# Two-layer transformer kernel: product with V in halves, maxima and keys in another DMA order, last layer in a new written order

## The chip, the cores and the metric

One Trainium2 chip, one of its cores. The metric is the time of one execution on the device in microseconds (us), the median of several runs; lower is better. Engines run their own instruction streams and meet at semaphores: PE (TensorE, matmul), ACT (ScalarE), DVE (VectorE), POOL (GpSimd) and SP, which here only issues DMAs.

## The reference, cut to what matters

Input: 1024 tokens of 512 values, fp32. Two layers, each an attention-like part and a feed-forward part, each on a normalised x and added to x.

```python
x = x + (LN(x) @ (block-masked W0).T + bias)              # 512 x 512
x = x + (silu(LN(x) @ W1.T) * (LN(x) @ W3.T)) @ W2.T      # 4-bit weights, hidden size 1376
h = LN(x)                                                 # attention: 32 heads of 16, 8 key/value heads
q, k, v = bitnet_linear(h, ...)                           # x @ sign(W).T * (mean|W| * scale), then nan_to_num:
                                                          # nan -> 0, +inf -> 1e6, -inf -> -1e6
a = softmax(q @ k.T / sqrt(16)) @ v                       # 1024 x 1024 scores for each of 32 heads
x = x + bitnet_linear(a, ...)                             # again with nan_to_num
r = softmax(LN(x) @ gate.T)                               # 8 experts
x = x + ((LN(x) * (r @ in_scale)) @ sign(W).T) * (r @ out_scale) + bias
```

## The kernel before, in words

All data of the attention stays on the chip. The host only lays arrays out. fp32 products that need accuracy are split into a high and a low part (fp32r), names ending in H and L.

**Attention.** The work is cut into 16 units (UNITS = CH x KVH): a unit is 512 queries (one of two chunks) of one key/value head and its four query heads (REP = 4). Two units make a pair. In a unit there are eight steps s, one for 128 keys each. A step, written in `attend` of the tensor block, does for unit U:

- `cols(j)`, j = 0 to 3 (`score_cols`, L1555): the scores of 128 keys (output partitions) against the 512 queries of query head j, for step s + 1, into a PSUM bank of three (KEYBANKS, chosen by `key_turn`); `key_bank_free` waits for the exp that last read the bank. The stationary operand has 50 rows: 48 rows are three terms of a split product and two rows carry the negative maximum, as high and low part.
- `rows(e, c)` (`score_rows`, L1536): the scores of 128 queries against all 1024 keys, for the coming unit, into two pairs of banks. They serve only for the row maximum that DVE takes (`row_max`, L1165, one of 128 x 1024 for each 128 queries of a head: 16 a unit, MAXT). They run AHEAD = 8 maxima ahead of the attention, so 24 stand before unit 0.
- `weigh` (L1568): the product with V for step s: for each query head a stationary 128 x 32 block (VS: 16 values and ones, which give the denominators) against PR, the exps (128 keys x 512 queries), fp32 in two passes, four heads in four column tiles of 32, so 8 matmuls, all added in PSUM bank 6.

Query heads and row scores lie in two lanes of 64 partitions, so that one `cols` and one `rows` matmul run side by side; "pair" in the text means such two. ACT takes the exp of each score block (L864) into PR and, once a unit, copies bank 6 to OT (L871) and the transposed maxima to MT (L802). PE transposes the negated maxima (`maxima`, L1545) at step CHAIN = 5.

**DMAs of the attention**, all in SP's queue, whose order is written by hand: `load_maxima` (L392) takes MT into the two rows of QS; `load_qs` (L387) takes the split queries of one unit; `collect` (L401, L403) moves a unit's numerators to NUM and denominators to DC; `publish` (L409, L412) writes the reciprocals of a pair (DVE, `inverse`, L1189) to DRAM and fetches them spread over 16 rows each into DEN. `ahead` joins the maxima for the next unit and the queries for the one after next. `load_ks` loads the keys of all eight heads in six DMAs of 512 KB; heads 0 and 1 have copies of their own (KF, KN).

**Queries of later units** are made finite by two engines: POOL (`next_q`) copies YQ to YC, makes two clamps (L582, L583) and their sum; DVE (`which_finite`, L1178; `keep_finite`, L1182) marks the finite values and copies them over; ACT and POOL split the result.

**The scale of the output product** needs mean|Wo|: four fp32 products ONES x RAWO[k] (L1741) between the row scores n = 16 to 22, added in PSUM.

**Last layer.** The tail works tile by tile (t = 0 to 7, 128 tokens). Its stages for t: `output` (L1578), `scaled` (L1228), `made_finite` (`finite`: L1138, L1139, L1142, L1144, L1146), `add_output` (L1236 to L1242, residual and statistics), `norm4` on POOL (L489, L621), `normal_x`, `turn_x`, `columns_x`, `logits` (L1639), `logit_max`, `exps`, `turn_route`, `route_high`, `route_low`, `channel_scales`, `scaled_input`, `high_z`, `low_z`, `last_layer` (L1669), `scaled_result` (L1288), `add_residual` (L638). In what order these stand on each engine is written out by hand, in one list for each engine; tiles 0 to 3 start during the last two units (`between`).

The first 275 us hold layer 0 and the projections; of these only a wait on two constants is touched.

## Time and profile before

| | us |
|---|---|
| median of 3 runs | 731.75 |
| lowest, highest | 731.02, 736.79 |
| profiled execution, its own time | 734.32 |
| its span in the profile | 732.4 |
| mean granted TensorE clock of it | 0.956 of full |

The profile is of one execution. Its span runs from the first to the last record; the rest of its own time lies around it. Times in rows are microseconds from the span's start, unless marked as mean ns. PEld is PE's weight load. A row of a group ends with the idle time of the engine before such instructions and what ended it.

### The profile page before, as it was taken

The page shows a single profiled execution, that of the slowest core. Times are in us where ns is not written, and L with a number is a line of the kernel's source. Part 1 is how long each engine was busy: PE and PEld are TensorE (multiplying, and loading weights), DVE is VectorE, ACT ScalarE, POOL GpSimd, SP SyncE. Part 2 cuts the span into 40 slices and gives each one's busy share as a digit, 9 for nine tenths or more (in the row PEclk, how much of TensorE's full clock was granted, in tenths as well). Part 3 has the DMA queues.
Part 4 walks back from the last instruction along what each step waited for, and adds up shares of the span by engine and source line. Part 5 has one row for each costly group of instructions (what it writes and reads, how often), then busy time and mean ns, then how long its engine had stood idle before and what let it go on. Part 6 is the DMA issues. An engine that isn't in the chain of part 4 may idle for free.

```text
span 732.4 us, 10328 instructions
## 1 busy us (share of the span) xinstructions
PE 668.0 (91%) x3580; PEld 391.9 (54%) x3580; DVE 588.4 (80%) x799; ACT 387.5 (53%) x736; POOL 183.4 (25%) x179
## 2 busy tenths in 40 slices
PE   2897999999999997999999999999999999899786
PEld 2785888778888883333333333333333333345565
DVE  6899777428767788779999999999999998763984
ACT  2341332102331243078878788888878888474242
POOL 2524232103221133012040130404022030130564
PEclk9999999999999996699999999999999999997969
DMA  8613443103000239801111101111110110000002
GB/s 312 148 31 84 130 116 108 63 1 115 29 1 1 70 83 166 95 22 35 31 47 27 43 9 43 33 31 47 27 43 11 45 31 10 16 17 1 0 30 86
DMA packets 23687, 41.01 MB, mean 56 GB/s; under 512 B 7488, under 2 KB 8832, under 8 KB 23128
## 3 DMA queue, kind: packets, MB, share of 16 engines
q1 hardware_dynamic: 23640, 40.40, 21.9%
q8 instruction: 28, 0.46, 0.3%
q14 instruction: 19, 0.16, 0.1%
HBM read 25.42 MB, written 2.22 MB: 38 GB/s over the span
## 4 chain that ended last, share of the span: by engine, by line
PE 54%; DVE 20%; ACT 10%; issue 9%; DMA 3%; POOL 3%; SPq 0%; POOLq 0%; DVEq 0%; ACTq 0%
PE PS L1568 15%; PE PS L1555 14%; ACT sb_PR L864 8%; PE PS L1404 5%; PE PS L1405 5%; PE PS L1406 5%; DVE sb_MX L1165 4%; PE PS L1512 3%; PE PS L1536 2%; DVE sb_XN L987 2%; DMA sb_QS<-sb_MT 2%; DVE sb_N L1032 1%; DVE sb_HF L1085 1%; DVE sb_UU L1079 1%; ACT sb_HH L736 1%
## 5 line engine op out<-in xcount | busy, mean ns | idle before, releaser
L1165 DVE TENSOR_REDUCE sb_MX<-PS 128x1 f32<-128x1024 f32 x256 | 300.6, 1217 | 36.3 <-PE PS L1536 35.7
L864 ACT ACTIVATE sb_PR<-PS 128x512 f32<-128x512 f32 x512 | 265.8, 605 | 61.5 <-PE PS L1555 60.7
L1536 PE MATMUL PS<-sb_KS,sb_QS 48*128 48x512 f32 x448 | 172.9, 463 | 0.6
L1555 PE MATMUL PS<-sb_QS,sb_KS 50*128 50x512 f32 x448 | 158.9, 444 | 16.0 <-ACT sb_PR L864 4.3
L1555 PEld LDWEIGHTS PS<-sb_QS,sb_KS 50*128 50x128 f32 x448 | 71.7, 184 | 135.9 <-ACT sb_PR L864 111.9
L1568 PE MATMUL PS<-sb_PR,sb_VS 128*32 128x512 f32 x1024 | 138.6, 614 | 1.7 <-ACT sb_OT L871 0.6
L1536 PEld LDWEIGHTS PS<-sb_KS,sb_QS 48*128 48x128 f32 x448 | 73.6, 184 | 7.5 <-DVE sb_MX L1165 2.9
L1404 PE MATMUL PS<-sb_XNH,sb_WH 128*128 128x512 f32 x176 | 69.7, 396 | 2.5 <-DVE sb_XNL L997 1.6
L1405 PE MATMUL PS<-sb_XNL,sb_WH 128*128 128x512 f32 x176 | 69.1, 393 | 0.0
L1406 PE MATMUL PS<-sb_XNH,sb_WL 128*128 128x512 f32 x176 | 69.0, 392 | 0.0
L489 POOL TENSOR_TENSOR sb_RSTD<-sb_MV,sb_NHALF 128x1 f32<-128x1 f32 (+2 forms) x26 | 15.3, 589 | 112.5 <-DVE sb_MV L1242 41.4
L724 ACT ACTIVATE sb_W2H<-sb_W2F 128x512 fp32r<-128x512 f32 x11 | 6.9, 632 | 64.7 <-DVE sb_W2F L1041 38.0
L501 POOL TENSOR_TENSOR sb_WL<-sb_WF,sb_WH 128x1024 fp32r<-128x1024 f32 x11 | 26.3, 2392 | 56.2 <-ACT sb_WH L691 56.2
L1568 PEld LDWEIGHTS PS<-sb_PR,sb_VS 128*32 128x32 f32 x1024 | 20.9, 108 | 36.1 <-ACT sb_PR L864 21.0
L1404 PEld LDWEIGHTS PS<-sb_XNH,sb_WH 128*128 128x128 f32 x176 | 33.3, 189 | 10.4 <-DVE sb_XNL L997 2.0
L561 POOL TENSOR_TENSOR sb_ONF<-sb_NUM,sb_DEN 128x512 f32 (+2 forms) x8 | 10.3, 1282 | 109.6 <-DMA sb_DEN<-inv 109.6
L1088 DVE TENSOR_TENSOR sb_HL<-sb_HF,sb_HH 128x512 fp32r<-128x512 f32 x22 | 25.1, 1141 | 15.4 <-ACT sb_HH L736 15.4
L1406 PEld LDWEIGHTS PS<-sb_XNH,sb_WL 128*128 128x128 f32 x176 | 33.5, 190 | 7.1
L1405 PEld LDWEIGHTS PS<-sb_XNL,sb_WH 128*128 128x128 f32 x176 | 33.5, 190 | 6.8
L1404 PE MATMUL PS<-sb_W2H,sb_HH 128*128 128x512 f32 x88 | 35.0, 397 | 1.2 <-DVE sb_HL L1088 1.2
L1406 PE MATMUL PS<-sb_W2H,sb_HL 128*128 128x512 f32 x88 | 34.4, 390 | 0.0
L1405 PE MATMUL PS<-sb_W2L,sb_HH 128*128 128x512 f32 x88 | 34.3, 389 | 0.0
(195 smaller groups left out, 999.8 us busy)
## 6 DMA issues: line engine op xcount, KB each, us to landing
sb_QS<-sb_QP SPq DMA_DIRECT2D x96, 64.0 KB, 2.2
sb_P<-in_p SPq DMA_DIRECT2D x22, 256.0 KB, 2.8
sb_S<-in_s SPq DMA_DIRECT2D x22, 256.0 KB, 4.1
sb_KS<-sb_KP SPq DMA_DIRECT2D x6, 512.0 KB, 18.3
sb_S<-in_s SPq DMA_DIRECT2D x44, 64.0 KB, 2.2
sb_X<-in_x SPq DMA_DIRECT2D x4, 512.0 KB, 8.9
out<-sb_ZO SPq DMA_DIRECT2D x8, 256.0 KB, 2.0
sb_NUM<-sb_OT SPq DMA_DIRECT2D x60, 32.0 KB
```

The source lines that it names most:

```text
L489: pool.tensor_tensor(RSTD[:, sl], MV[:, sl, 1], NHALF[:, sl], ALU.pow).then_inc(sem("rstd_done"), 1)
L501: pool.tensor_tensor(WL[:, par], WF[:].rearrange("p (w k) o -> p w k o", w=2), f32(WH[:, par]), ALU.subtract).then_inc(sem("wl_done"), 1)
L864: act.activation(PR[:, s % 2, j], PS[:, key_bank(key_turn(U, s, j))], ACT.Exp, scale=float(HD) ** -0.5).then_inc(sem("exp_done"), 1)
L1088: dve.tensor_tensor(HL[:, slot, DIM * c:DIM * c + DIM], HF[:, c], f32(HH[:, slot, DIM * c:DIM * c + DIM]), ALU.subtract).then_inc(sem("hl_ ...
L1165: dve.tensor_reduce(MX[:, par, i % LANES, i // LANES:i // LANES + 1], PS[:, b:b + 2], mybir.AxisListType.XY, ALU.max).then_inc(sem("max_do ...
L1404: pe.matmul(dst, stat[0], mov[0], start=first, stop=False)
L1405: pe.matmul(dst, stat[0], mov[1], start=False, stop=False)
L1406: return pe.matmul(dst, stat[1], mov[0], start=False, stop=last)
L1512: ins = pe.matmul(PS[:, bank], w, x[:, k, cs], start=(k == 0 and x is XNH), stop=(k == KT - 1 and x is XNL))
L1536: ins = pe.matmul(PS[:, b + c], QS[at:at + SROWS, slot, j, P * qt:P * qt + P], keys(n // MAXT if isinstance(n, int) else None, g)[at:at + ...
L1555: pe.matmul(PS[:, key_bank(turn)], keys(U, U & (KVH - 1))[at:at + MROWS, P * s:P * s + P], QS[at:at + MROWS, U & (RING - 1), HEAD_AT[j] // ...
L1568: ins = pe.matmul(PS[at:at + 32, 6], VS[:, par, s], PR[:, s % 2, j], start=(s == 0), stop=(s == TT - 1), tile_position=(0, at))
```

## The change

What it does:

- **Product with V.** In units 1 to 13, `weigh` is issued as two halves of 256 queries. The first stands after `cols(1)` (at s = 0 after `rows(1, 0)`), the second where the whole stood. ACT's copy of bank 6 moves from after the first exp of step 1 to after the last exp of step 0. Unit 0, 14 and 15 keep the whole product.
- **DMA order.** Keys are loaded head by head, each head in six small DMAs: 2 and 3 at the start, 4 and 5 behind the first maxima, 6 and 7 behind the queries of unit 0, 0 and 1 behind the queries of unit 1. `publish` is split, and the fetch of reciprocals stands behind the next maxima. In the last three units the maxima go before the publish.
- **Start.** The wait for the last projection moves from the first row score to n = 17. POOL adds the four parts of RAWO to one, and one product is left (after n = 20). The scores of unit 0 stand before the last row score.
- **Finite queries.** POOL makes the mark (y * 0 + 0, not 0 where y isn't finite); DVE writes the clamped values over the marked ones in two halves.
- **Last layer.** POOL clamps (`guard4`: min 1e6 then max -1e6, and the mark); DVE keeps one scalar_tensor_tensor and the predicated copy. The transposition of the last unit's maxima stands before the first output tile. The hand-written lists are replaced by others; the first part of `output` for tile 4 moves into the last unit.
- The two constants for the first transposes share one semaphore.

The diff, cut to its core:

```diff
-            def load_ks():
-                for r in range(NTERM):
-                    for a in range(LANES):
-                        at = LANE * a + HD * r
-                        sp.dma_start(f32(KS[at:at + HD]), f32(KP[:, K_PART[r]])).then_inc(sem("ks_loaded"), 16)
+            def keys(g):
+                sp.wait_ge(sem("ks_loaded"), (g or KVH) * KS_SEM - 2 * KS_SEM)
+                for g in (g, g + 1):
+                    load_group(KS[:, g], g, "ks_loaded")
...
             load_group(KN, 1, "kn_loaded")
-            load_ks()
...
+            for g in (2, 3):
+                load_group(KS[:, g], g, "ks_loaded")
+            sp.wait_ge(sem("qp_done"), 2)
+            load_qs(2, 0)
             sp.wait_ge(sem("mt_done"), 1)
             load_maxima(0, 0)
...
+            keys(4)
+            ahead(0, 0)
+            queries(0, 1, 0)
+            keys(6)
...
             for U in range(1, UNITS - 3):
                 collect(U - 1, (U - 1) % 2, (U - 1) // 2, ((U - 1) // 2 + 1) % 2)
                 if U % 2 == 0:
                     publish(U // 2 - 1, U // 2 % 2)
-                ahead(U, (U + 1) // 2 + 1, U % RING, True)
+                ahead(U, U % RING)
+                if U % 2 == 0:
+                    fetch(U // 2 - 1, U // 2 % 2)
+                queries(U, (U + 1) // 2 + 1, U % RING)
+                if U == 1:
+                    keys(0)
...
             collect(UNITS - 3, 1, PAIRS - 2, 1)
+            ahead(UNITS - 2, (UNITS - 2) % RING)
             publish(PAIRS - 2, 1)
-            ahead(UNITS - 2, PAIRS - 1, (UNITS - 2) % RING, False)
+            fetch(PAIRS - 2, 1)
...
+            pool.wait_ge(sem("abso_done"), 1)
+            for n, (a, b) in enumerate(((0, 1), (2, 3), (0, 2))):
+                if n == 2:
+                    pool.wait_ge(sem("abso_done"), 3)
+                pool.tensor_tensor(RAWO[:, a], RAWO[:, a], RAWO[:, b], ALU.add).then_inc(sem("abso_done"), 1)
             scaled_output()
...
+            def guard4(t):
+                pool.wait_ge(sem("eys_done"), t + 1)
+                if t >= 2:
+                    pool.wait_ge(sem("efinite_done"), t - 1)
+                pool.tensor_scalar(EYP[:, t % 2], EYS[:, t % 2], 1e6, -1e6, ALU.min, ALU.max).then_inc(sem("emarked"), 1)
+                pool.tensor_scalar(EMK[:, t % 2], EYS[:, t % 2], 0.0, 0.0, ALU.mult, ALU.add).then_inc(sem("emarked"), 1)
...
-                        if s == 1 and j == 0 and not first:
+                        if s == 0 and j == REP - 1 and not first:
 
                             act.wait_ge(sem("pv_done"), U * TT)
...
             def made_finite(t):
-                dve.wait_ge(sem("eys_done"), t + 1)
-                finite(EYS[:, t % 2], EYP[:, t % 2], EYN[:], EFIN[:], "efinite", t)
+                dve.wait_ge(sem("emarked"), t * 2 + 1)
+                dve.scalar_tensor_tensor(EYP[:, t % 2], EYS[:, t % 2], 0.0, EYP[:, t % 2], ALU.max, ALU.min).then_inc(
+                    sem("eguarded"), 1)
+                dve.wait_ge(sem("eguarded"), t + 1)
+                dve.wait_ge(sem("emarked"), t * 2 + 2)
+                dve.copy_predicated(EYS[:, t % 2], EMK[:, t % 2].bitcast(I32), EYP[:, t % 2]).then_inc(sem("efinite_done"), 1)
...
-            def weigh(U, par, s, first):
+            def weigh(U, par, s, first, blocks, b):
...
+                qs = slice(DIM // blocks * b, DIM // blocks * (b + 1))
                 for j in range(REP):
                     at = 32 * HEAD_AT[j]
-                    ins = pe.matmul(PS[at:at + 32, 6], VS[:, par, s], PR[:, s % 2, j], start=(s == 0),
-                                    stop=(s == TT - 1), tile_position=(0, at))
-                ins.then_inc(sem("pv_done"), 1)
+                    ins = pe.matmul(PS[at:at + 32, 6, qs], VS[:, par, s], PR[:, s % 2, j, qs],
+                                    start=(s == 0 and b == 0), stop=(s == TT - 1 and b == blocks - 1),
+                                    skip_group_check=blocks > 1, tile_position=(0, at))
+                if b == blocks - 1:
+                    ins.then_inc(sem("pv_done"), 1)
...
+                    blocks = 1 if first or left < 2 * MAXT else 2
                     cols(0)
                     rows(0, 0)
                     rows(0, 1)
                     cols(1)
+                    if blocks == 2 and s > 0:
+                        weigh(U, par, s, first, blocks, 0)
                     cols(2)
                     rows(1, 0)
+                    if blocks == 2 and s == 0:
+                        weigh(U, par, s, first, blocks, 0)
                     cols(3)
                     rows(1, 1)
-                    weigh(U, par, s, first)
+                    weigh(U, par, s, first, blocks, blocks - 1)
                     between(U, s)
 
-            pe.wait_ge(sem("ys_done"), len(PROJ))
             pe.wait_ge(sem("qs_loaded"), QS_SEM)
             pe.wait_ge(sem("kf_loaded"), KS_SEM)
             for n in range(MAXT + AHEAD):
+                if n == MAXT + AHEAD - 1:
+                    pe.wait_ge(sem("mt_done"), 1)
+                    pe.wait_ge(sem("ks_ones"), 16 * LANES * 3)
+                    for j in range(REP):
+                        score_cols(0, 0, j)
...
-                    ins = pe.matmul(PS[:, 6], ONES[:], RAWO[:, k], start=(k == 0), stop=(k == KT - 1))
...
+                if n == MAXT + 4:
+                    pe.wait_ge(sem("abso_done"), 4)
+                    pe.matmul(PS[:, 6], ONES[:], RAWO[:, 0], start=True, stop=True).then_inc(sem("abso_sums"), 1)
...
             def between(U, s):
                 if (U, s) == (UNITS - 2, 4):
+                    maxima(U + 1, 1)
                     output_early(0)
```

## Rows read from the trace of the kernel before

**Rows 1.** The page, part 1: busy time, share, instructions
```profile
PE 668.0 (91%) x3580; PEld 391.9 (54%) x3580; DVE 588.4 (80%) x799; ACT 387.5 (53%) x736; POOL 183.4 (25%) x179
```

**Rows 2.** Windows of a middle stretch and of the end
```profile
core 0: us, PE busy (x) PEld busy (x) DVE busy (x) ACT busy (x) POOL busy (x), PEclk, DMA share, GB/s
469.00:490.00 21.00, 20.07 (x130) 7.81 (x128) 19.52 (x20) 17.69 (x35) 1.57 (x2) 1.00 0.12 27
665.00:732.00 67.00, 52.70 (x258) 39.76 (x257) 45.30 (x84) 21.51 (x50) 29.27 (x27) 0.82 0.08 32
```

**Rows 3.** Timeline of one step (start, us, engine, line, tiles, count, idle before)
```profile
449.73 0.49 PE L1555 MATMUL PS<-sb_QS,sb_KS 50*128 50x512 f32 x1
...
450.07 0.39 PE L1555 MATMUL PS<-sb_QS,sb_KS 50*128 50x512 f32 x1
...
450.26 2.06 ACT L864 ACTIVATE sb_PR<-PS 128x512 f32<-128x512 f32 x4 [0.54 <-PE PS L1555]
...
450.30 1.11 PE L1555 MATMUL PS<-sb_QS,sb_KS 50*128 50x512 f32 x2
450.50 2.35 DVE L1165 TENSOR_REDUCE sb_MX<-PS 128x1 f32<-128x1024 f32 x2 [0.25 <-PE PS L1536]
450.91 0.18 PEld L1555 LDWEIGHTS PS<-sb_QS,sb_KS 50*128 50x128 f32 x1 [0.43 <-ACT sb_PR L864]
...
451.35 1.07 PE L1568 MATMUL PS<-sb_PR,sb_VS 128*32 128x512 f32 x8
...
452.34 0.50 PE L1555 MATMUL PS<-sb_QS,sb_KS 50*128 50x512 f32 x1
```

**Rows 4.** Timeline, POOL: the copies into VS after units 0 and 13
```profile
335.23 0.29 POOL L578 COPY sb_VS<-sb_V 128x128 f32 x1 [21.01 <-PE PS L1568]
...
612.20 0.30 POOL L578 COPY sb_VS<-sb_V 128x128 f32<-128x128 f32 x1 [17.94 <-PE PS L1568]
```

**Rows 5.** Timeline, PE: a product of 128 columns in column tiles
```profile
652.69 0.40 PE L1645 MATMUL PS<-sb_ID,sb_RE 128*32 128x128 f32 x6
...
653.02 0.66 PE L1629 MATMUL PS<-sb_ID,sb_XE 128*128 128x128 f32 x4
```

**Rows 6.** Groups of instructions by line, 341 to 597 us, DVE
```profile
L1182 DVE COPY_PREDICATED sb_YP<-sb_FIN,sb_YC 128x512 f32<-128x512 int32 x6 | 4.4, 735 | 0.0
...
L1189 DVE RECIPROCAL sb_RC<-sb_DC 128x32 f32<-128x32 f32 x6 | 2.1, 354 | 0.0
```

**Rows 7.** Chain that ended last: DMAs of the maxima (start, us, what)
```profile
302.18 8.39 DMA sb_QS<-sb_MT
...
371.64 3.59 DMA sb_QS<-sb_MT
...
635.60 2.79 DMA sb_QS<-sb_MT
```

**Rows 8.** Timeline, SP's queue after unit 1
```profile
352.80 3.76 SPq L387 DMA_DIRECT2D sb_QS<-sb_QP  x6
```

**Rows 9.** Timeline, PE: the first row of scores
```profile
276.24 0.74 PE L1536 MATMUL PS<-sb_KF,sb_QS 48*128 48x512 f32 x4 [0.78 <-ACT sb_YQ L768]
```

**Rows 10.** Groups of instructions by line, 290 to 312 us, PE
```profile
L1741 PE MATMUL PS<-sb_RAWO,sb_ONES 128*128 128x512 f32 x8 | 6.7, 932 | 0.0
```

**Rows 11.** Groups of instructions by line, 664 to 733 us, DVE
```profile
L1288 DVE SCALAR_TENSOR_TENSOR sb_ZO<-PS,sb_RM,sb_OS 128x512 f32<-128x512 f32 x8 | 6.0, 749 | 6.2 <-PE PS L1669 6.2
...
L1144 DVE TENSOR_TENSOR sb_EYP<-sb_EYP,sb_EYN 128x512 f32<-128x512 f32 x4 | 4.9, 1230 | 0.0
L1142 DVE TENSOR_SCALAR sb_EFIN<-sb_EYS 128x512 f32<-128x512 f32 x4 | 3.9, 974 | 0.0
...
L1139 DVE TENSOR_SCALAR sb_EYN<-sb_EYS 128x512 f32<-128x512 f32 x4 | 2.8, 690 | 0.0
...
L1138 DVE TENSOR_SCALAR sb_EYP<-sb_EYS 128x512 f32<-128x512 f32 x4 | 2.6, 661 | 0.0
```

**Rows 12.** Groups of instructions by line, 341 to 597 us, POOL
```profile
L582 POOL TENSOR_SCALAR sb_YP<-sb_YC 128x512 f32<-128x512 f32 x5 | 9.6, 1917 | 1.0 <-POOL sb_YC L587 1.0
...
L583 POOL TENSOR_SCALAR sb_YN<-sb_YC 128x512 f32<-128x512 f32 x5 | 3.3, 655 | 0.4
```

More of the change, by code:

```diff
@@ L410, in publish, with fetch @@
                     sem("inv_stored"), 16)
+            def fetch(pair, turn, heads=2 * REP):
+                back = INV[turn, 0:heads]
                 sp.wait_ge(sem("inv_stored"), 16 * pair + 16)
@@ L437, in _, with load_ones @@
                 load_group(KF, 0, "kf_loaded", (part,))
+            def load_ones(dst):
+                for a in range(LANES):
+                    at = LANE * a + SROWS
+                    sp.dma_start(f32(dst[at:at + MROWS - SROWS]).rearrange("p (x c) -> p x c", c=P),
+                                 ONES[0:2 * TT]).then_inc(sem("ks_ones"), 16)
+            load_ones(KF)
             load_qs(1, 1)
@@ L537, in _ @@
                 else:
-                    rest(u, u % 2, [KP[:, e, c] if kind == "k" else QP[:, e] for e in range(2)])
+                    rest(u, YP[:, u % 2], [KP[:, e, c] if kind == "k" else QP[:, e] for e in range(2)])
                     pool.wait_ge(sem("split_done"), u + 1)
@@ L553, in scaled_output @@
                 pool.tensor_tensor(SOB[:], SOB[:], OSC[:], ALU.mult).then_inc(sem("sob_done"), 1)
-                for name in ("ks_loaded", "kf_loaded", "kn_loaded"):
-                    pool.wait_ge(sem(name), KS_SEM)
-                pool.memset(CS[:], 0.0).then_inc(sem("cs_zero"), 1)
             def halves(pair, rows, turn, name, n):
@@ L607, in _ @@
                 halves_pair(i - 1, i & 1)
+            two_units(1)
+            pool.wait_ge(sem("kf_loaded"), KS_SEM)
+            pool.wait_ge(sem("kn_loaded"), KS_SEM)
+            pool.wait_ge(sem("ks_loaded"), KVH * KS_SEM)
+            pool.memset(CS[:], 0.0).then_inc(sem("cs_zero"), 1)
+            with pool.Fori(2, PAIRS - 1) as i:
+                two_units(i)
             pool.wait_ge(sem("css_high"), 1)
@@ L663, in _ @@
             add_residual(2)
+            add_biasf(3)
             add_residual(3)
+            add_biasf(4)
+            add_biasf(5)
             add_biasf(6)
+            add_residual(4)
+            add_residual(5)
             add_biasf(7)
-            for t in range(QT, TT):
-                add_residual(t)
+            add_residual(6)
+            add_residual(7)
         @block.scalar
@@ L769, in take, with high_part @@
                                    scale=SQK[:, col:col + 1]).then_inc(sem("ys_done"), 1)
[L771 to L772 removed]
+            def high_part(y, dst):
+                act.activation(dst, y, ACT.Copy).then_inc(sem("part_hi"), 1)
             for t in range(TT - 1):
@@ L1195, in maxima @@
                         inverse(pair, slice(0, P), turn)
-                    if s == 1 and q is not None:
-                        which_finite(q)
-                    if s == 3 and q is not None:
+                    if s == 4 and q is not None:
                         dve.wait_ge(sem("guarded"), q)
```

305 lines of the change are left out of this document (148 added, 157 removed).

## The prediction

> **What bounds the kernel now.** I read the page first: PE 91% busy, DVE 80%, ACT 53% [rows 1]. Busy PE is no proof, since ends of matmuls are modelled, so I went on by stage. Four stages matter: dense layers (0 to 275 us, which the change hardly touches), the first row maxima (275 to 316, row by row with little on ACT), sixteen attention units (to 665), and the last layers. In the middle of a unit DVE is busy 19.5 of 21 us, PE 20.1, ACT 17.7, at full clock [rows 2]: two engines near their ends. The timeline of one step shows the loop [rows 3]. PE starts the first key-score pair at 449.73; ACT can start on it at 450.26; the fourth pair needs the PSUM bank that this exp frees, so it starts only at 450.91; the product with V follows at 451.35 and holds PE to 452.34. That is 2.61 us, and the same again in every step. Within it ACT idles 0.54, DVE 0.25. The chain is score, exp, score, product, score. Over whole units: VS is overwritten at the end of unit 0 at 335.23 and at the end of unit 13 at 612.20, 276.97 us for 13 units, 21.3 each [rows 4].
>
> **The halved product.** PE's pieces of a step, from [rows 3]: first pair 0.34 to the next (450.07), each further pair 0.23 (450.30), last pair to the product 0.43 when it starts after a wait (450.91 to 451.35); 0.10 of this is the weight load that a pair in a row hides, so 0.33 without the wait. The product takes 0.99. Without waits a step is 0.34 + 0.23 + 0.23 + 0.33 + 0.99 = 2.12; the remaining 0.49 is the wait for the exp. The change puts half a product between the second and third pair, in that hole, which costs another change between pairs and product. Step after, with h for a half: 0.34 + 0.33 + h + 0.34 + 0.33 + h = 1.34 + 2h. What is h? The trace has no 256-column product. A 128-column one in column tiles took 0.33 from start to the next matmul [rows 5], the 512-column one 0.99: on a line between them 256 columns take 0.55. Bounds are 0.50 (half of 0.99) and 0.99 (halving saves nothing). I take 0.56: a step of 2.46. Does a wait come back? The fourth pair now starts at 0.34 + 0.33 + 0.56 + 0.34 = 1.57 after the first, and its exp is ready at 1.18 (450.91 - 449.73): no. The exps of step s that the early half needs end 0.35 into the step (fourth score out at 2.0, exp 0.52 each), and it starts at 0.67: no. DVE takes 2.36 for its two maxima, so only 0.10 is spare per step where 0.25 was. Into that must fit two halves of the predicated copy (half of 735 ns, say 0.4 each, every second unit), the reciprocal (0.35, every second unit) and the two small instructions of the negated maxima (at most another 0.35, every unit) [rows 6]. That is 0.7 to 1.2 per unit against 0.8 of slack; I add 0.3 per unit. Unit after: 8 x 2.46 + 0.2 for the transpose of the maxima + 0.1 for the change of unit (estimates; 8 x 2.61 leaves 0.4 a unit for both now) + 0.3 = 20.3, against 21.3: 1.0 us in each of units 1 to 13, 13 us. With h = 0.50 DVE sets the pace, 19.9 per unit, 18 us; with h = 0.64 the gain is nought.
>
> The trace shows what a change of shape costs here: 0.10 before the product and 0.11 in front of the pair after it. The Trainium skill, page TensorEngine Tiling (Array Packing), section Key Properties, says that changing the tiling mode, and not just the tile, drains the engine. By that rule the doubled number of changes is the price of this edit; the trace agrees that there is one.
>
> **Maxima in front.** The chain passes over the DMA of the maxima into QS three times: 8.39 us at 302, 3.59 at 371, 2.79 at 635 [rows 7]. The first stands behind the load of the keys of all heads; now 64 KB pieces for only two heads stand ahead of it, so 2.8 as at 635. The second stood behind a publish and SP's wait for its write to DRAM: 0.8 more in landing and some 1.7 in waiting (an estimate: one small transfer, less than the 2.79 for two), so 2.5 us of PE wait go (0 to 3.6). The third waited for a publish that waited for DVE; now the transposition comes before the first output tile and the load before the publish. PE stood still for the 2.79 and a little of the issue before it: 3 us go (0 to 4). What is late next there is the step's exps, which have slack. A price: keys for heads 0 and 1 are now 12 issues after the queries of unit 1. Six issues took 3.76 [rows 8], so SP is held 7.5 us at about 356 and the collection of unit 1's results, on which DVE's reciprocal (in unit 2, step 4) waits, comes late. SP had about 7 us idle there; at the faster pace I count a stall of 1.2 us (0 to 4), with the row maxima queued behind it on DVE and then PE's rows. The 36 further small loads have SP's idle time; PE's waits for later heads lie 10 us or more behind their loads.
>
> **Start of attention (275 to 316).** Scores start at 276.24 after a wait for the last projection's copy [rows 9]; that wait moves behind: 0.9 us. DVE loses one mark of finite values: 0.4. Four fp32 products ONES x RAWO, 6.7 us of PE in all, stand between row maxima [rows 10]; three go to three Pool additions, for which Pool has idle time. PE gains some 4.7, but part was hidden by the row maximum in progress: 2.7. The exps of unit 0 begin before the last row maximum: 0.5 to 1, but only because the maxima's DMA no longer ends late. Sum 4 us, bounds 2 and 7.
>
> **Last layer.** Each of eight tiles loses three of five DVE instructions; in the stretch after 664 these are two clamps (0.66 and 0.69), the mark (0.97), the addition (1.23) and the copy (0.74 by [rows 6]), 4.3 us a tile; a scalar_tensor_tensor (0.75) and the copy are left, 1.5 [rows 11]. For tiles 4 to 7 that is 11 us of DVE, which was busy 45.3 of the 67 us from 665 to 732 [rows 2]. But PE's idle time there is 67 - 52.7 = 14 us, of which the last result, addition and store keep 5; PE has a mean granted clock of 0.82, so spends part of the stretch at its 1.2 GHz level, and that need not go. I take 7 us, bounds -3 and 13. Pool's new pair costs 0.66 each if like the min-then-max row, 1.92 each if like the max-then-min row [rows 12]; the written order is min first, so I take 1.3 a tile, hidden by two or three DVE instructions put between. If they cost 1.9 each, 15 us more on Pool in the stretch where it adds bias and residual, and the gain is gone.
>
> Here the trace shows DVE's addition of two SBUF operands at 1.23 in the mean, while the one whose first operand is in PSUM and which does more work takes 0.75 [rows 11]. The Trainium skill, page SBUF — State Buffer, on the shared port pair, calls it an exclusive lock held for the whole instruction, which fits these two rows: more Pool work would take back part of DVE's gain, since the new DVE instruction reads two operands too. That belongs to rival (b), not to the sum.
>
> Edits at nothing: the joined semaphore of BLK and ID; Pool's extra mark in next_q (0.7 to 1.9 us by [rows 12], every second unit; Pool is busy 1.6 us in 21 in [rows 2] and then waits for ACT); ACT's copy of OT one step earlier (ACT has 0.4 a step); the moved memset of CS and its loads.
>
> **Sum.** -13 - 2.5 - 3 + 1.2 - 4 - 7 = -28.3. The profiled execution took 734.3 (span 732.4), so 706; it lies 2.6 above the median 731.75 of the runs, so 703.5.
>
> **Rivals.** (a) *Two half products cost two whole ones' overhead* (slower). If h is 0.72, a step is 2.78, +0.17 over 104 steps = +18 against -15 elsewhere; the whole kernel breaks even near 0.70. At h = 0.80: 2.94, +34, so about 750. For it: each half needs its own eight weight loads and a change of shape. Against it: the 128-column row at 0.33. Chance 7%. (b) *DVE or nothing new bounds the units and the tail returns nothing*: h near 0.6, so -5 in the units; -4 at the start and -4.3 for the maxima net of the stall; the tail +2, because Pool's clamps stand before DVE and block its two-operand additions: -11, about 720. For it: the addition at 1.23. Against it: DVE loses three instructions that suffer in the same way. 20%. (c) *The change does its half only*: maxima were hidden anyway and PE's gain at the start goes into DVE, but units gain 13 and the tail 7: 709; near the forecast, counted into it. (d) *More*: h = 0.50 (-18) and the tail at 13: 703.5 - 5 - 6 = 692.5. 12%. Forecast with (c): 61%.
>
> **How the numbers follow.** The range reaches from (d), rounded to 690, to a little beyond (b), 724, since of the unknown costs h alone spans 18 us. A measurement can tell about 1% (7 us). Faster by over 1%: forecast, (d), nearly all of (b), 0.88; within 1% 0.05; slower by over 1%: (a), 0.07.
>
> **What would show it.** Steps in units 1 to 13 of 2.4 to 2.5 us, with DVE's idle before row maxima under 0.1 and no PE wait for the first exp; VS copies 20.3 apart. Halves of 0.55. The first key scores 4 us earlier. No wait of PE for the maxima at units 2 and 15; one DVE wait of about 1 us for DC in unit 2. Pool's clamps at 0.66 and PE's idle time after 665 well under 14 us. Wrong if halves take over 0.64, if DVE waits for Pool's guards, or if PE stays at the low clock for longer in the last 60 us.

## The result, and the profile after

The changed kernel took 713.39 us in the median of 4 runs (707.68 to 716.15), the kernel before beside it 731.9 (731.02 to 736.79, 4 runs): a ratio of 0.9724, 95% interval 0.9649 to 0.9798. The profiled executions took 716.15 and 734.32, with spans of 714.4 and 732.4: 18.0 us less, where the sum forecast 28.3. Here and below, ratios and their intervals leave out runs more than 1.5% above the fastest of their kernel, while medians and ranges have every run; where the two disagree, the ratio is the fairer comparison.

The page of the changed kernel: busy times, TensorE's granted clock in 40 slices of 18 us, and the group of the products with V. (Line numbers in rows of after are those of the changed file: L1599 are the key scores, formerly L1555, L1580 the row scores, L1614 the products with V, L1213 the row maxima.)

```profile
PE 671.4 (94%) x4406; PEld 388.5 (54%) x4406; DVE 575.2 (81%) x775; ACT 396.0 (55%) x736; POOL 206.4 (29%) x205
...
PEclk9999999999999998558987999999999999999989
...
L1614 PE MATMUL PS<-sb_PR,sb_VS 128*32 128x256 f32 (+1 forms) x1856 | 165.4, 429 | 0.1
```

PE is busier than before [rows 1], yet the kernel is faster: the share of busy time tells nothing by itself. What matters is the clock line. It has one dip at the start of attention and a second (an 8 and a 7 among nines) near 375 us. The windows, with columns as in [rows 2], give both their size.

```profile
300.00:325.00 25.00, 24.56 (x85) 9.48 (x84) 15.97 (x17) 11.52 (x22) 2.77 (x2) 0.50 0.11 32
365.00:385.00 20.00, 17.77 (x117) 6.30 (x113) 11.99 (x13) 10.94 (x22) 5.16 (x7) 0.66 0.19 46
469.00:490.00 21.00, 21.00 (x201) 8.08 (x201) 20.36 (x22) 18.72 (x37) 5.88 (x6) 1.00 0.11 26
624.00:665.00 41.00, 36.76 (x230) 18.78 (x222) 21.52 (x46) 24.43 (x54) 18.59 (x20) 0.96 0.05 15
665.00:714.00 49.00, 42.18 (x217) 31.72 (x216) 36.33 (x67) 19.99 (x47) 35.86 (x34) 0.86 0.12 44
```

The middle stretch (469 to 490) is now full on PE, and DVE has 20.4 of 21, at full clock. The timeline of PE for one step there has the form that the prediction worked out:

```profile
430.31 0.49 PE L1599 MATMUL PS<-sb_QS,sb_KS 50*128 50x512 f32 x1
...
430.64 0.39 PE L1599 MATMUL PS<-sb_QS,sb_KS 50*128 50x512 f32 x1
...
430.97 0.64 PE L1614 MATMUL PS<-sb_PR,sb_VS 128*32 128x256 f32 x8
...
431.54 0.49 PE L1599 MATMUL PS<-sb_QS,sb_KS 50*128 50x512 f32 x1
...
432.20 0.64 PE L1614 MATMUL PS<-sb_PR,sb_VS 128*32 128x256 f32 x8
...
432.77 0.49 PE L1599 MATMUL PS<-sb_QS,sb_KS 50*128 50x512 f32 x1
```

First pair to second 0.33, second pair to the half product 0.33, half product to the next pair 0.57; twice this is 2.46 us, against 2.61 [rows 3]. The 0.64 of the product's row is its modelled end; start to start is what counts. Now the copies into VS, one at the end of each unit:

```profile
334.85 0.29 POOL L591 COPY sb_VS<-sb_V 128x128 f32<-128x128 f32 x1 [27.75 <-PE PS L1614]
355.04 0.29 POOL L591 COPY sb_VS<-sb_V 128x128 f32<-128x128 f32 x1 [2.93 <-PE PS L1614]
383.74 0.29 POOL L591 COPY sb_VS<-sb_V 128x128 f32 x1 [2.80 <-PE PS L1614]
403.75 0.29 POOL L591 COPY sb_VS<-sb_V 128x128 f32 x1 [3.05 <-PE PS L1614]
...
444.54 0.29 POOL L591 COPY sb_VS<-sb_V 128x128 f32 x1 [3.05 <-PE PS L1614]
...
607.73 0.30 POOL L591 COPY sb_VS<-sb_V 128x128 f32<-128x128 f32 x1 [13.51 <-PE PS L1614]
```

Every second copy also waits in Pool's own queue, so pairs of units are the honest measure: 403.75 to 444.54 is 40.8, that is 20.4 a unit, and 403.75 to 607.73 is 203.98 for ten. Units 2 and 3 took 48.7 (355.04 to 403.75): 7.5 to 8.3 more than each later pair, and 7.9 more than the same two units of the kernel without the pause, below. The span's 18.0 us divide so: to the end of unit 0, 334.85 for 335.23, **-0.4**; units 1 to 13, 272.9 for 277.0, **-4.1**; from there to the end, 106.7 for 120.2, **-13.5**.

What happened in unit 2 is in the timeline. SP's queue, then DVE, then PE:

```profile
355.99 8.51 SPq L368 DMA_DIRECT2D sb_KS<-sb_KP  x12
364.61 2.43 SPq L400 DMA_DIRECT2D sb_NUM<-sb_OT  x4
367.08 0.64 SPq L402 DMA_DIRECT2D sb_DC<-sb_OT  x1
```

```profile
366.12 0.17 DVE L1221 SCALAR_TENSOR_TENSOR sb_NM<-sb_MX,sb_NM 128x16 fp32r<-128x16 f32 x1
368.99 0.35 DVE L1234 RECIPROCAL sb_RC<-sb_DC 128x32 f32<-128x32 f32 x1 [2.70 <-DMA sb_DC<-sb_OT]
```

```profile
366.98 0.64 PE L1614 MATMUL PS<-sb_PR,sb_VS 128*32 128x256 f32 x8
...
370.48 0.79 PE L1580 MATMUL PS<-sb_KS,sb_QS 48*128 48x512 f32 x1 [2.23 <-DVE sb_MX L1213]
...
371.63 1.08 PE L1614 MATMUL PS<-sb_PR,sb_VS 128*32 128x256 f32 x8
```

The keys of heads 0 and 1 hold SP for 8.51 us; the denominators (sb_DC) land late; DVE's reciprocal waits 2.70 us, with the row maxima queued behind it; PE waits 2.23 us for a PSUM bank that a maximum frees. Behind this pause the same half product takes 1.08 instead of 0.64, a half-step 2.16 instead of 1.23, and the granted clock of the window is 0.66: TensorE went down to its 1.2 GHz level and stayed there until about 383. Before the pause, from 326 to 367, it was busy for 40.6 of 41 us at a granted clock of 1.00.

### The profile page after: what moved, and what is told of

Its sections match the earlier page's. It is cut to its first block, busy times and chain, and to the rows that moved or that the text cites. A ratio compares the mean times of both kernels' runs of the same rounds, so it can differ in the third digit from the quotient of the medians.

```text
span 714.4 us, 12023 instructions
## 1 busy us (share of the span) xinstructions
PE 671.4 (94%) x4406; PEld 388.5 (54%) x4406; DVE 575.2 (81%) x775; ACT 396.0 (55%) x736; POOL 206.4 (29%) x205
## 3 DMA queue, kind: packets, MB, share of 16 engines
HBM read 25.42 MB, written 2.22 MB: 39 GB/s over the span
## 4 chain that ended last, share of the span: by engine, by line
PE 67%; DVE 16%; issue 6%; ACT 4%; POOL 3%; SPq 2%; DMA 1%; POOLq 0%; DVEq 0%; ACTq 0%
PE PS L1599 21%; PE PS L1614 19%; PE PS L1449 5%; PE PS L1451 5%; PE PS L1450 5%; PE PS L1580 4%; PE PS L1556 3%; DVE sb_MX L1213 2%; DVE sb_XN L1035 2%; ACT sb_PR L908 2%; PE PS L1627 2%; DVE sb_N L1080 1%; SPq L368 1%; DVE sb_HF L1133 1%; DVE sb_UU L1127 1%
## 5 line engine op out<-in xcount | busy, mean ns | idle before, releaser
L1213 DVE TENSOR_REDUCE sb_MX<-PS 128x1 f32<-128x1024 f32 x256 | 304.8, 1219 | 28.0 <-PE PS L1580 25.8
L908 ACT ACTIVATE sb_PR<-PS 128x512 f32<-128x512 f32 x512 | 274.9, 599 | 61.8 <-PE PS L1599 43.8
L1580 PE MATMUL PS<-sb_KS,sb_QS 48*128 48x512 f32 x448 | 170.5, 456 | 2.2 <-DVE sb_MX L1213 2.2
L1614 PE MATMUL PS<-sb_PR,sb_VS 128*32 128x256 f32 (+1 forms) x1856 | 165.4, 429 | 0.1
L1599 PE MATMUL PS<-sb_QS,sb_KS 50*128 50x512 f32 x448 | 160.0, 451 | 1.1 <-ACT sb_PR L908 0.7
L1599 PEld LDWEIGHTS PS<-sb_QS,sb_KS 50*128 50x128 f32 x448 | 67.0, 187 | 91.2 <-ACT sb_PR L908 67.6
L1614 PEld LDWEIGHTS PS<-sb_PR,sb_VS 128*32 128x32 f32 x1856 | 37.0, 109 | 80.8 <-issue 54.4
L1580 PEld LDWEIGHTS PS<-sb_KS,sb_QS 48*128 48x128 f32 x448 | 69.1, 188 | 5.5 <-DVE sb_MX L1213 5.3
```

Source lines behind the costliest of these rows:

```text
L908: act.activation(PR[:, s % 2, j], PS[:, key_bank(key_turn(U, s, j))], ACT.Exp, scale=float(HD) ** -0.5).then_inc(sem("exp_done"), 1)
L1213: dve.tensor_reduce(MX[:, par, i % LANES, i // LANES:i // LANES + 1], PS[:, b:b + 2], mybir.AxisListType.XY, ALU.max).then_inc(sem("max_do ...
L1580: ins = pe.matmul(PS[:, b + c], QS[at:at + SROWS, slot, j, P * qt:P * qt + P], keys(n // MAXT if isinstance(n, int) else None, g)[at:at + ...
L1599: pe.matmul(PS[:, key_bank(turn)], keys(U, U & (KVH - 1))[at:at + MROWS, P * s:P * s + P], QS[at:at + MROWS, U & (RING - 1), HEAD_AT[j] // ...
L1614: ins = pe.matmul(PS[at:at + 32, 6, qs], VS[:, par, s], PR[:, s % 2, j, qs], start=(s == 0 and b == 0), stop=(s == TT - 1 and b == blocks ...
```

## The experiments

Each kernel is the changed one with an edit, but for one built on the kernel before and those built on the kernel without the pause, which say so. The kernels were run in three series, each on a chip of its own. Ratios are against the kernel before in the same series (medians 735.91, 735.54 and 732.62); each kernel has 5 or 6 runs. "The changed kernel" in a comparison of medians or ratios is its second set of runs, which comes first here.

**The changed kernel again**

> The changed kernel, unchanged, once more. Its first profile showed two stretches at the low clock (0.50): 280 to 324 us, and 370 to 382 us behind DVE's wait for DC in unit 2. Theory A (the clock follows from what the kernel does): both stretches stand here again at the same places within a few us, time 713 +- 4. Theory B (the clock is chance): one of them is absent or elsewhere, and the time moves by 5 us or more with it.

715.3 us (706.65 to 726.6), ratio 0.9681 (0.9624 to 0.9738). Its trace has the wait of 2.22 us at 366.74 and units 2 and 3 of 50.6 us. Both low stretches are back at their places, which is what theory A expects; the first is shorter here, and unit 0 ended at 331.07, 3.8 us earlier than in the first profile of the same code. All runs of this kernel spread over 20 us, the four that lie within 1.5% of the fastest over 9; those of before over 8.

**Whole products with V**

```
-                    blocks = 1 if first or left < 2 * MAXT else 2
+                    blocks = 1
```

> All of the change but the halves: every product with V is issued whole at the old place. Theory A (halves give 0.15 us a step, 0.9 to 1.0 a unit): 10 to 13 us slower than e0_after, steps of 2.60, and the wait for DC in unit 2 is small or gone, since steps are slower, which may give 2 to 8 us back: net 4 to 12 slower. Rival (the halves are worth little and the rest of the change is the gain): within 3 us of e0_after.

718.83 us, ratio 0.978 (0.9739 to 0.982): by the medians 3.5 us above the changed kernel, by the ratios 7.3. Each of its later units takes 0.8 us more. DVE and PE in unit 2:

```profile
368.17 0.35 DVE L1234 RECIPROCAL sb_RC<-sb_DC 128x32 f32<-128x32 f32 x1 [1.37 <-DMA sb_DC<-sb_OT]
```

```profile
369.66 0.49 PE L1580 MATMUL PS<-sb_KS,sb_QS 48*128 48x512 f32 x1 [0.49 <-DVE sb_MX L1213]
```

The slower pace leaves DVE a wait of 1.37 and PE one of 0.49, and no fall of the clock follows. So in the traces most of what the halves gain in twelve units is lost in one: units 1 to 13 take 276.5 us here, and 272.9 and 274.8 in the two profiles of the changed kernel. By the ratios more of the gain is left than by these profiles.

**Keys of heads 0 and 1 one unit later**

```
-                if U == 1:
+                if U == 2:
                     keys(0)
```

> The keys of heads 0 and 1 are loaded behind the queries of unit 2, not of unit 1, so that the collection of unit 1's results isn't behind 12 DMA issues. Theory A (the late collection makes DVE wait 2.7 us, PE falls to the low clock after it, together 8.3 us): no DVE wait for DC, no low clock in unit 2, 7 to 9 us faster than e0_after (ratio to before about 0.961). Rival 1 (only the 2.7 us wait is lost, the clock falls anyway): 2 to 3 us faster. Rival 2 (the wait moves to unit 3 or 4): no change.

724.17 us (714.77 to 733.0), ratio 0.9866 (0.9814 to 0.9918): slower, not faster. Its three fastest runs (714.77, 720.7, 722.1) are slower too than the four fastest of the changed kernel (706.65 to 715.59). The edit missed a second customer of these keys: Pool waits for all of them before it clears CS, and it makes the next queries finite behind that. POOL, DVE and PE in its trace, then the windows:

```profile
380.31 0.95 POOL L632 MEMSET sb_CS<- 96x1024 f32 x1 [5.90 <-DMA sb_KS<-sb_KP]
...
385.63 1.26 POOL L606 TENSOR_TENSOR sb_YP<-sb_YP,sb_YN 128x512 f32<-128x512 f32 x1
387.01 1.23 DVE L1213 TENSOR_REDUCE sb_MX<-PS 128x1 f32<-128x1024 f32 x1 [3.92 <-POOL sb_YP L606]
...
388.29 0.61 PE L1580 MATMUL PS<-sb_KS,sb_QS 48*128 48x512 f32 x1 [3.48 <-DVE sb_MX L1213]
```

```profile
365.00:385.00 20.00, 19.81 (x190) 7.36 (x182) 17.43 (x17) 17.65 (x35) 7.51 (x9) 1.00 0.32 82
385.00:395.00 10.00, 6.71 (x37) 2.32 (x39) 6.63 (x7) 3.72 (x7) 3.09 (x3) 0.68 0.01 2
```

The wait for sb_DC is gone and the clock is 1.00 where it had been 0.66; a pause of 3.48 us came some 18 us later, and the fall of the clock came with it. So the edit failed as a cure, but it is good evidence: the low stretch follows the pause, not a fixed time.

**Four products with ONES in place of Pool's additions**

```
-            for n, (a, b) in enumerate(((0, 1), (2, 3), (0, 2))):
-                ...
-                if n == MAXT + 4:
-                    pe.matmul(PS[:, 6], ONES[:], RAWO[:, 0], start=True, stop=True)
+                if n >= MAXT and n % 2 == 0:
+                    pe.matmul(PS[:, 6], ONES[:], RAWO[:, k], start=(k == 0), stop=(k == KT - 1))
```

> The four fp32 products with RAWO are back between the first row scores, and POOL's three additions are gone. Theory A (these full-array products are what brought PE's clock back at about 306 us in the kernel before; without them it stays at 1.2 GHz to 324, and steps of 4.06 us in place of 2.6 eat the 4 us won): clock up near 305 to 310, unit 0 ends 3 to 8 us earlier than in e0_after. Rival (the clock comes back at the same time whatever these products do): unit 0 ends 2 to 5 us later than in e0_after.

720.44 us (712.85 to 726.83), ratio 0.9773 (0.9714 to 0.9831), some 5 us above the changed kernel by the medians and 6.8 by the ratios; the intervals overlap a little. Unit 0 ends at 337.48, later than in any profile with the one product (331.04 to 334.85). Its clock over 300 to 325 us is 0.57; the two profiles of the changed kernel have 0.50 and 0.73 there. That three full products at the start hold the clock up is not borne out; that taking them away was a gain agrees with the times.

**The halves alone, on the kernel before**

The kernel before with these edits of the change and nothing else (`weigh` with its blocks is as in the diff of the change):

```
-                        if s == 1 and j == 0 and not first:
+                        if s == 0 and j == REP - 1 and not first:
...
-                    weigh(U, par, s, first)
+                    if blocks == 2 and s > 0:
+                        weigh(U, par, s, first, blocks, 0)
...
+                    weigh(U, par, s, first, blocks, blocks - 1)
```

> The kernel before with nothing but the halved products with V in units 1 to 13 (the copy of OT on ScalarE moved from step 1 to step 0 with them). If the halves are worth what the steps of the changed kernel show (units 3 to 13 of 20.36 us against 21.3), units 1 to 13 shorten by some 12 us of the 277.0 of before, provided that TensorE keeps the high clock in them: 732 to 736 before, some 720 to 724 here. Rival: the dense halves themselves bring the clock down once more, as in unit 2 of the changed kernel (0.50 for 14 to 17 us there): then 6 to 8 us of it go and the gain is 4 to 6. Rival: without maxima in front of the queries a unit somewhere waits for them, and the trace shows TensorE idle behind a DMA of sb_QS.

722.51 us (718.77 to 726.1), ratio 0.9821 (0.9787 to 0.9855): 13.0 us below the kernel before. Its copies after units 0 and 13:

```profile
338.74 0.29 POOL L578 COPY sb_VS<-sb_V 128x128 f32 x1 [24.28 <-PE PS L1570]
...
605.29 0.29 POOL L578 COPY sb_VS<-sb_V 128x128 f32<-128x128 f32 x1 [16.23 <-PE PS L1570]
```

266.55 us for 13 units where [rows 4] give 276.97: 10.4, and no pause nor low clock in them.

**No pause in unit 2**

```
-                if U == 1:
+                if U == 2:
                     keys(0)
-                if U == 4:
+                if U == 5:
                     sp.wait_ge(sem("cs_zero"), 1)
...
             two_units(1)
+            two_units(2)
             pool.wait_ge(sem("kf_loaded"), KS_SEM)
...
-            with pool.Fori(2, PAIRS - 1) as i:
+            with pool.Fori(3, PAIRS - 1) as i:
```

> The changed kernel with heads 0 and 1 of the keys fetched one unit later (in the kernel before last, the load stood in unit 1 of SP's loop and made VectorE wait 2.70 us for sb_DC, TensorE 2.2 us) and with GpSimd's wait for all keys and its memset of CS one pair later too, since the first try at this left that wait where it was and moved the stall to TensorE at the end of unit 2 (3.48 us, with the granted clock at 0.50 right behind it). Theory: the stall of 2.2 us and the fall of the clock that follows it are one cost of some 8 us. Then unit 2 takes 20.3 us here instead of 27.8 to 28.7, the clock stays 1.00 from unit 1 to the last layer, and the time is 7 to 9 us below the changed kernel on the same chip (its median was 713 to 715): some 706. Rival: the clock falls some 40 us after it rose whatever the engines wait for (then unit 2 or 3 has a stretch at 0.50 with no wait ahead of it and the time is within 2 us of the changed kernel).

706.81 us (705.03 to 708.05), ratio 0.9605 (0.9577 to 0.9632). Run once more in the third series:

> The same kernel as e6_no_stall, run again beside the next three, which are built on it. Expected within 0.3% of its first median, 706.8 us, with units 1 to 13 at 20.4 us each.

704.89 us (702.79 to 706.77), ratio 0.962 (0.9591 to 0.9649). This beats both kernels, and its runs lie within 3 to 4 us of each other. Against the changed kernel that is 8.5 us less by the medians and 5.6 by the ratios (intervals 0.9577 to 0.9632 and 0.9624 to 0.9738, which just overlap). Three views of the first of the two traces, the window, SP and DVE:

```profile
365.00:385.00 20.00, 20.00 (x193) 7.47 (x191) 19.34 (x19) 17.64 (x35) 8.45 (x9) 1.00 0.32 83
```

```profile
357.24 0.64 SPq L402 DMA_DIRECT2D sb_DC<-sb_OT  x1
...
372.46 8.13 SPq L368 DMA_DIRECT2D sb_KS<-sb_KP  x12
380.70 2.46 SPq L400 DMA_DIRECT2D sb_NUM<-sb_OT  x4
```

```profile
364.71 0.35 DVE L1235 RECIPROCAL sb_RC<-sb_DC 128x32 f32<-128x32 f32 x1
```

The keys still hold SP for 8 us, but behind unit 2's queries, in front of a collection that nobody wants for another unit. PE waits for nothing between 335 and 600 us. Units 1 to 13 take 265.13 us (333.23 to 598.36), 20.4 each, against 272.9 in the changed kernel.

**No pause, whole products**

The last kernel with `blocks = 1`, as above.

> The same as the last (keys of heads 0 and 1 and the memset of CS later) with whole products of 512 columns in place of halves. Theory: with no stall in either, the halves show their full worth: 13 units of some 0.95 us less with them, so this kernel is 11 to 13 us slower than the one with halves and some 2 us faster than the changed kernel with whole products alone (718.8), since unit 2 loses its wait (24.0 us there, 21.2 here). Rival: the halves are worth only the 3.5 us that the first comparison showed: then 3 to 5 us slower.

714.62 us (712.53 to 716.99), ratio 0.9728 (0.9698 to 0.9757). Units 1 to 13 take 275.34 (332.13 to 607.47), 21.2 each. The halves are worth 10.2 us in the units once the pause is gone, and 7.8 in the medians. In the profiles the rest is given back in the last layer, where this kernel keeps the clock better than the one with halves and no pause: its windows of the last layer, and behind them the other's.

```profile
624.00:665.00 41.00, 36.24 (x238) 19.14 (x234) 22.94 (x48) 25.11 (x56) 18.20 (x20) 1.00 0.05 15
665.00:703.00 38.00, 34.48 (x197) 26.05 (x197) 33.49 (x62) 18.15 (x42) 31.51 (x31) 0.96 0.09 35
```

```profile
624.00:665.00 41.00, 37.31 (x222) 20.47 (x222) 21.96 (x45) 22.99 (x53) 18.34 (x20) 0.88 0.03 7
665.00:703.00 38.00, 33.70 (x171) 25.67 (x169) 29.81 (x55) 15.34 (x35) 30.47 (x30) 0.87 0.13 50
```

From the end of unit 13 it is 103.2 us with whole products and 107.8 with halves (106.8 in its second profile), with the same last layer. Why the clock differs was not tested.

**A pause planted in unit 8**

On the kernel without the pause:

```
+                if U == 7:
+                    for n in range(12):
+                        sp.dma_start(out[0:HD, n % TT, ...], ID[0:HD]).then_inc(sem("planted"), 16)
```

> The kernel without the stall (keys of heads 0 and 1 and the memset of CS later), with twelve small loads of 16 rows planted in SP's queue after the queries of unit 7: they write 8 KB each into parts of the output that the last stores overwrite. They hold SP for some 8 us, as the keys of heads 0 and 1 did in unit 1 of the changed kernel, so the collection of unit 7 starts near 485 instead of 476.8, sb_DC lands some 3 us after VectorE's reciprocal wants it (487.1), and TensorE waits 2 to 3.5 us. Theory: such a pause of TensorE in dense halves is what brings the granted clock to 0.50: a stretch of 10 to 17 us at 0.50 follows it, unit 8 or 9 is 8 to 10 us longer, and the time 7 to 10 us above the kernel it is built on. Rival: the clock fell in unit 2 because the chip had just come out of the long low stretch of the start; deep in the attention it stays at 1.00, and the price is the pause alone, 2 to 3.5 us. Rival: the pause is absorbed: within 1 us.

706.34 us, ratio 0.9632 (0.9605 to 0.9659), 1.4 above its neighbour. The small loads were issued faster than the keys (6.42 us for twelve, not 8), so DVE waited only this:

```profile
DVE sb_RC L1239 <- DMA sb_DC<-sb_OT: 0.6, 1, 0.6
```

PE had no wait at all and the clock stayed at 1.00. The dose was too small, so this run doesn't decide between the theories; it shows that a late landing of 0.6 us is absorbed.

**The clamps on VectorE**

```
-                pool.tensor_scalar(EYP[:, t % 2], EYS[:, t % 2], 1e6, -1e6, ALU.min, ALU.max)
-                pool.tensor_scalar(EMK[:, t % 2], EYS[:, t % 2], 0.0, 0.0, ALU.mult, ALU.add)
+                dve.tensor_scalar(EYP[:, t % 2], EYS[:, t % 2], 1e6, -1e6, ALU.min, ALU.max)
+                dve.tensor_scalar(EMK[:, t % 2], EYS[:, t % 2], 0.0, 0.0, ALU.mult, ALU.add)
```

> The changed kernel with the two marking instructions of each last-layer block (the clamp to 1e6 and the product with zero) on VectorE in place of GpSimd, the orders of all engines as they are. The trace of before has such instructions on VectorE at 0.66 to 0.97 us, so eight blocks put 11 to 13 us of work on VectorE in the last layer. Theory: VectorE is what the last layer waits for at least half of the time, so the last layer takes 5 to 9 us longer (from the end of unit 13: some 112 to 116 us against 106.7). Rival: TensorE and its clock set the last layer and the order alone brought the 13.5 us: then within 2 us of the changed kernel. Rival: GpSimd's 823 and 765 ns were themselves on the path: then it is faster.

717.85 us (710.47 to 728.32), ratio 0.9722 (0.9679 to 0.9764), against 0.9681 (0.9624 to 0.9738) for the changed kernel: inconclusive, since unit 2's pause is in both and spreads the times. So the same edit on the kernel without it:

> The kernel without the stall, with the two marking instructions of each last-layer block on VectorE in place of GpSimd: the same edit as in e7_clamps_on_dve (whose profile had 113.6 us from the end of unit 13 against 106.7, at a lower clock), now on a kernel whose times spread less. Theory: some 1.4 us a block on VectorE, half of it on the path: 4 to 7 us slower than the kernel it is built on. Rival: nothing, since TensorE with its clock sets the last layer: within 1.5 us.

710.61 us (708.55 to 712.62), ratio 0.9693 (0.9663 to 0.9724), 5.7 above the kernel that it is built on; from the end of unit 13 it took 113.6 us against 106.8. DVE's groups by line from 640 us on:

```profile
L1261 DVE TENSOR_SCALAR sb_EYP<-sb_EYS 128x512 f32<-128x512 f32 x4 | 1.7, 424 | 0.0
...
L1262 DVE TENSOR_SCALAR sb_EMK<-sb_EYS 128x512 f32<-128x512 f32 x4 | 3.9, 963 | 0.0
L1264 DVE SCALAR_TENSOR_TENSOR sb_EYP<-sb_EYS,sb_EYP 128x512 f32<-128x512 f32 x4 | 3.8, 949 | 0.0
...
L1268 DVE COPY_PREDICATED sb_EYS<-sb_EMK,sb_EYP 128x512 f32<-128x512 int32 x4 | 3.0, 753 | 0.1
```

Eight blocks with 1.39 us more each (0.42 for the clamp, 0.96 for the mark) are 11 us; about half of it shows in the time. DVE's work is not the only difference: from 624 to 665 the mean clock is 0.79 here, and 0.92 and 0.88 in the two profiles of the kernel that it is built on. How much of the 6.8 us each of the two brings was not tested.

**The fetch of reciprocals in front of the maxima again**

On the kernel without the pause:

```
                     publish(U // 2 - 1, U // 2 % 2)
+                    fetch(U // 2 - 1, U // 2 % 2)
                 ahead(U, U % RING)
-                if U % 2 == 0:
-                    fetch(U // 2 - 1, U // 2 % 2)
...
-            ahead(UNITS - 2, (UNITS - 2) % RING)
             publish(PAIRS - 2, 1)
             fetch(PAIRS - 2, 1)
+            ahead(UNITS - 2, (UNITS - 2) % RING)
```

> The kernel without the stall, with SP's queue in the order of the kernel before in one respect: the fetch of the reciprocals right behind their publication, and the maxima of the next unit behind both (in units 2 to 12 and ahead of unit 15). By the prediction this is worth 2.5 us in unit 2, nothing in the later even units, and some part of the 3 us before unit 15. Theory: with nothing else late, TensorE waits for the maxima in no even unit by more than 0.5 us, since the fetch's wait for its store is 1.3 to 1.8 us and the maxima had that slack, and 1 to 3 us come back before unit 15: 1 to 3 us slower. Rival: each even unit (2, 4 ... 12) waits some 1 to 2 us for the maxima, in all 6 to 12 us slower, more if the clock falls in any of these waits.

713.21 us (708.34 to 716.04), ratio 0.9722 (0.9686 to 0.9758): 8.3 slower. In the even units there is one wait, of 0.6 us, and units 1 to 13 take 265.8, 0.7 more than in its neighbour. Unit 0 ends 1.5 us later, in a stretch that this edit does not touch. The rest, 7.0 us, lies behind unit 13. PE's timeline before unit 15, and the window with it:

```profile
620.63 0.40 PE L1627 MATMUL PS<-sb_SGO,sb_ELO 128*128 128x512 f32 x1
624.00 0.74 PE L1599 MATMUL PS<-sb_QS,sb_KS 50*128 50x512 f32 x4 [2.97 <-DMA sb_QS<-sb_MT]
```

```profile
620.00:630.00 10.00, 7.03 (x36) 2.89 (x35) 6.56 (x11) 4.62 (x9) 6.68 (x8) 0.83 0.13 39
```

A pause of 2.97 us, right behind it a clock of 0.66 from 625 to 630 (1.00 in the kernel that it is built on), and from 624 to 665 a mean clock of 0.79 where that kernel has 0.88 and 0.92 in its two traces. The part from the end of unit 13 takes 113.8 us against 106.8. The pause itself explains 3.0 of the 7.0; the remainder goes with the lower clock.

## Why the prediction was right, and where its steps were off

The forecast of 703.5 was low by 9.9 us; the measured 713.39 lies in the range, between the forecast and rival (b). None of rival (b)'s causes held: but for units 2 and 3 the units run at the forecast pace, and the last layer returns more than forecast. Against the sum the profile misses 10.3 us: units 1 to 13 gave 4.1 where 14.3 were forecast, the start 0.4 for 4, the rest 13.5 for 10. The last two misses, 3.6 and 3.5, cancel by luck. Rival (c) stands in the text at 709, but its own terms, 13 and 7 off 731.75 and 1.2 for the stall, give 713. It was right that the maxima of unit 2 were hidden, and at the start this profile looks as it says; but the maxima before unit 15 were not hidden, and neither rival foresaw the fall of the clock, which is what the time lacks.

*The halved product: right.* h was taken as 0.56 and is 0.57; the step of 2.46 was met to the hundredth, the unit is 20.4 for 20.3, no exp is waited for, and PE without waits has the pieces that were summed. The term of 13 us counted against 21.3 was somewhat large: the halves alone give 10.4 in the units of their own trace, and 10.2 against whole products without a pause. (The medians have 13.0 and 7.8, but they hold the start and the last layer too.) The change's own units already take 21.2 with whole products.

*Maxima in front, unit 2: mis-sized.* The prediction took 2.5 us from a chain that passes over a DMA for 3.59 [rows 7]. A chain shows how long the transfer took, not how long PE stood still. The view of waits of the kernel before has 0.4 us for that DMA, and putting the old order back brings 0.6. The row to read was the wait.

*Maxima in front, before unit 15: right in kind, too small in size.* Forecast 3; old order back 8.3 in the medians, 7.0 from the end of unit 13, of which 2.97 is the wait itself and the remainder goes with a lower clock. The kernel before has the wait too, 3.02 us, so of what it lost there 3 us are measured and the clock's part is not.

*The stall for sb_DC: the step that failed.* The cause was named, the queue too (12 issues, 7.5 us forecast, 8.51 measured). The price was put at 1.2 us, bounds 0 to 4. Two errors: DVE waits 2.70, and PE's pause of 2.2 is followed by some 14 to 17 us at the 1.2 GHz level, which the sum put at nothing. Without the pause units 2 and 3 take 40.8 us in place of 48.7 and 50.6 in the two profiles; the median falls from 715.3 to 706.8, 8.5 us, and by the ratios 0.9681 and 0.9605 it is 5.6. So the term was some +8 in the profiles, outside its bounds; the ratios alone, with their intervals, would not exclude a value inside them. With +8 in the sum the forecast would have been 710.

*The start: the work came earlier, the time did not.* The first key scores start at 304.47, before at 310.71: 6.2 us, more than the 4 forecast. But the first window above has 24.6 of 25 us busy at 0.50, and unit 0 ends 0.4 earlier. In the eleven profiles of kernels with this start (all built on the changed kernel but the one with four products) unit 0 ends 0.4 to 4.2 us earlier than at 335.23, 2.6 in the mean, with the stretch at 0.50 of varying length; the kernel before with the halves alone, whose start is that of before, ended it at 338.74. So the old start varies as well, and against the mean of its two profiles the new one ends 4.4 us earlier. The term of 4 was right as an order of magnitude for the engines' work, and the clock takes part of it, by an amount that varies between executions of one kernel.

*The last layer: right in size, its parts not separated.* With the maxima it gave 13.5 where 3 + 7 were forecast. From the end of unit 13 the nine profiles with the new last layer and the maxima in front have 103.2 to 108.6 us, 106.6 in the mean, and the two with the old one 120.2 and 116.9: 11.9 in the means. Undone singly, the maxima cost 7.0 us of it and the clamps 6.8, the forecast 7. Each of the two came with the same lower clock (0.79 from 624 to 665), so they need not add, and the new written order was not tried alone: its share stays open. Pool's clamps in the changed kernel, by groups from 646 us on, and DVE's with them:

```profile
L648 POOL TENSOR_SCALAR sb_EYP<-sb_EYS 128x512 f32<-128x512 f32 x4 | 3.2, 794 | 1.2 <-DVE sb_EYS L1269 1.1
L649 POOL TENSOR_SCALAR sb_EMK<-sb_EYS 128x512 f32<-128x512 f32 x4 | 3.1, 782 | 0.3
```

```profile
L1277 DVE COPY_PREDICATED sb_EYS<-sb_EMK,sb_EYP 128x512 f32<-128x512 int32 x4 | 3.9, 986 | 0.1
...
L1273 DVE SCALAR_TENSOR_TENSOR sb_EYP<-sb_EYS,sb_EYP 128x512 f32<-128x512 f32 x4 | 2.7, 684 | 0.0
```

They cost 0.79 and 0.78, near the lower of the two forecasts and far from the 1.92 of the other order [rows 12]. With Pool doing them, DVE's copy takes 986 ns; with DVE doing them, 753. The Trainium skill, page SBUF — State Buffer, section Who interferes with whom, describes the port pair that these two engines share as an exclusive lock: the copy agrees, 0.23 us a block, but DVE's scalar_tensor_tensor goes the other way (684 and 949), so these rows do not prove it.

## What to carry to other kernels

Price a wait by what follows it: a pause of TensorE of 2 us in the middle of dense work cost 8 in the units here, and a load moved by one unit, together with the wait of every other engine on it, gave them back. When a bulk load is put into a queue, ask what small, due transfer stands behind it, and ask each engine that waits for the load, not just the obvious one. For the gain of an earlier transfer read the view of waits, not the length of the DMA in the chain.

## What was not expected of the hardware

In every profile with a pause of PE of 1.7 us or more in the halved units, a low clock follows directly: pauses of 2.23 and 2.22 (the changed kernel, twice), 1.77 (four products with ONES), 1.85 (clamps on VectorE), 3.48 (first try with later keys); after those of 0.49 and 0.6, and in the profiles with none, it stays at 1.00. Before the pauses the clock was at its 2.4 GHz level. It is no general law: the kernel before waits 3.02 us for the maxima until 638.43, and its granted clock is 1.00 there and in each window to 660.

```profile
630.00:640.00 10.00, 6.90 (x39) 3.27 (x37) 9.69 (x21) 3.10 (x7) 2.43 (x3) 1.00 0.10 30
```

The same wait in two kernels with halves was followed by a fall: 2.96 us until 631.58 with the halves alone, then 0.62 and 0.70 in the two windows to 640, and 2.97 us until 624.00 with the fetch in front, then 0.66 to 630. Whether the denser work ahead of it makes the difference was not tested.

These two falls stand before unit 15, so unit 2 is not the only place where one follows a pause. A planted pause large enough deep in attention would have been the direct test; the one tried was too small. Open too is what decides the length of the low stretch at the start, which differs between executions of the same code (a granted clock of 0.50 and of 0.73 over 300 to 325 us), and why the kernel with whole products keeps its clock in the last layer.
